# A vision block with routed experts: down products and q, k, v from fp16 halves, and a new order of the first pass

## The chip, the cores and the metric

The kernel runs on one core of one Trainium2 chip. The metric is the device time of one execution in microseconds. Three runs of the kernel before took 1051.25, 1058.82 and 1059.13 us, a median of 1058.82.

## The reference

The input x is [8, 512, 256, 4]. All arithmetic is fp32. B = 8 images, C = 256 channels, S = 512 tokens and one class token, 4104 rows in all.

```python
h = einsum('bhid,oi,od->bho', x, weighted_sum, weight)          # tokens
h = concat([cls_tok, h], axis=1)                                # [8, 513, 256]

z = layernorm(h)
q, k, v = (z @ w_qkv.T + b_qkv) split into 16 heads of 16
logits = einsum('bnhd,bngd->bnhg', q, k) * 256**-0.5            # heads attend to heads
att = einsum('bnhg,bngd->bnhd', softmax(logits), v)             # within one token
h = h + transpose(att, (0, 2, 1, 3)).reshape(b, n, c) @ w_out.T + b_out

z = layernorm(h)
p = softmax(z @ W_router); top 2 of 8 experts, weights normalized
y_e = (silu(z @ W_gate[e] + b_gate[e]) * (z @ W_up[e] + b_up[e])) @ W_out[e] + b_out[e]
h = h + sum over the two experts of weight_e * y_e              # M = 512 hidden
```

## The kernel before

There are three stages. The first pass (`attend_stage`) makes tokens, attention, the output projection and the router, and scatters each row's normalized values to the rows of its two experts in DRAM. The experts' stage (`expert_stage`) works through 40 tiles of 256 rows, and the last (`combine_stage`) adds two expert rows to each row of h.

**The first pass** holds rows in 33 tiles of 128; tile 32 (`CLS`) is the class tokens. They are taken in 17 groups g: the class tile alone, then pairs. A loop over i from -1 to 18 is a pipeline written out by hand, and each engine (a `@block` function) has its own copy of the loop, in which the helpers' order is the order of its queue. Waits on semaphores are what ties the engines; each engine works strictly in its order. In iteration i: the tokens of the pair i + 2 (`tokens`, 8 fp32 products of 256 columns a tile), transposes of z1 and q, k, v of group i + 1 (`transpose_z1`, `queries`, `keys`, `make_v`), and for group i the logits in 8 bursts of 4 blocks (`logits`; two bursts go together, one for each tile of the pair), then their maximum on VectorE (`largest`), the maxima turned by TensorE (`turn_max`) and split (`split_max`). The maxima go by DMA (`store_max`, SP) into the stacked q; with them the logits are made again (`keyed`), ScalarE takes the exponentials (`exponent`) and TensorE multiplies by v (`values`). The bursts use two banks in turn, so `logits(g, p)` waits for the maxima of all earlier bursts, and `keyed(g, p)` for the exponentials of the earlier ones. `reorder` on VectorE turns the stacked q and k into the layout of the bursts; the bursts of group i + 1 in the next iteration wait for it.

Behind the attention come, for a pair of tiles at a time, `transpose_att`, `project`, `residual` (adds to h and takes the statistics), and an iteration later `second_norm`, `transpose_z2`, the router product (`route` on TensorE), `copy_rl`, the halves of the rows (`row_high` on ScalarE, `row_low` on VectorE). The keys, the projection and the router product share one bank (`KY_BANK`), so `project` waits for `rl_read`, which `copy_rl` sets. For each image of four tiles `route` on VectorE makes the mask, `ranking` on TensorE counts, `weights_of` and `slots_of` on VectorE finish, and `scatter` on GpSimd writes 8 times. The ranking shares a bank with the transposes of z1, so `transpose_z1` waits for `rank_read` of every image routed in an earlier iteration. Which tiles are taken when stands in `att_tiles`, `z2_tiles` and `routed_in`.

The gate and up weights of the 8 experts are turned into two fp16 halves in the same loop: `load_gu` (SP), in even iterations `weight_size` (VectorE) and `weight_max` (GpSimd), in the odd ones `weight_scale` (VectorE), `split_high` (ScalarE), `split_low` (VectorE) and `store_gu` (SP), a 1 MB DMA to DRAM.

**The experts' stage** is a loop over tiles, the first 10 and the last ones written out, the others in a hardware loop of four tiles a round. The functions of the four engines name what they do by a lag: `at(-1)` is the next tile, `at(0)` the present, `at(1)` the one before. TensorE makes gate and up products for c = 0 to 3 from halves (high by high, high by low, low by high, L1479 to L1481), 48 products of 256 columns a tile, transposes the next tile's rows (L1512), and makes the down products in fp32 (`project`, L1490), 8 of 256 columns, each of which appears as two records. ScalarE takes the silu (L1415), scales the output rows (L1423) and copies the transposed rows (L1430); VectorE multiplies (L1457) and adds the bias to the output (L1447); GpSimd scatters the output (L1394). The down weights lie in fp32 in their own buffer, `down`, which the first pass uses as scratch.

## Time and profile before

| what | value |
|---|---|
| runs | 1051.25, 1058.82, 1059.13 us |
| profiled execution | 1048.48 us |
| its span | 1046.2 us |
| mean granted clock of TensorE | 0.922 |
| TensorE busy | 877.0 us (84%) |
| VectorE busy | 533.5 us (51%) |
| ScalarE busy | 365.6 us (35%) |
| GpSimd busy | 206.4 us (20%) |
| moved by DMA | 123.97 MB |

Times in the profile count from the start of the span. The first pass reaches to some 607 us, the experts' tiles run from 625 to 1000, and the rest is the combination. L numbers are lines of the kernel before. A timeline row has a start, a duration, the engine, the line, what was written and read, and a count where several instructions are merged; brackets hold the idle time before it and what ended that. TensorE's durations overlap, as products are pipelined: the distance between starts is what a product costs. VectorE's overlap by some 0.08 us too.

### The profile page before, as it was taken

The page shows a single profiled execution, that of the slowest core. Times are in us where ns is not written, and L with a number is a line of the kernel's source. Part 1 is how long each engine was busy: PE and PEld are TensorE (multiplying, and loading weights), DVE is VectorE, ACT ScalarE, POOL GpSimd, SP SyncE. Part 2 cuts the span into 40 slices and gives each one's busy share as a digit, 9 for nine tenths or more (in the row PEclk, how much of TensorE's full clock was granted, in tenths as well). Part 3 has the DMA queues.
Part 4 walks back from the last instruction along what each step waited for, and adds up shares of the span by engine and source line. Part 5 has one row for each costly group of instructions (what it writes and reads, how often), then busy time and mean ns, then how long its engine had stood idle before and what let it go on. Part 6 is the DMA issues. An engine that isn't in the chain of part 4 may idle for free. (4 is left out here: it accounts for less than half of the span.)

```text
span 1046.2 us, 20839 instructions
## 1 busy us (share of the span) xinstructions
PE 877.0 (84%) x6430; PEld 721.7 (69%) x6431; DVE 533.5 (51%) x1285; ACT 365.6 (35%) x695; POOL 206.4 (20%) x303
## 2 busy tenths in 40 slices
PE   4779999998989989899767519999999999999910
PEld 3557777776777867677546308888888888888810
DVE  5476766776768677676643332223233323233326
ACT  1123333433343433433322214444444444444400
POOL 2010101130412214022030431122222112222110
PEclk9789999999999999999776658999999999999965
DMA  5546463453635447353442145632111111111039
GB/s 173 143 105 174 111 189 77 125 172 106 213 92 156 124 117 213 96 150 75 89 165 91 41 164 216 213 110 62 52 50 55 55 51 57 51 58 52 13 116 366
DMA packets 143542, 123.97 MB, mean 118 GB/s; under 512 B 82968, under 2 KB 118079, under 8 KB 140272
## 3 DMA queue, kind: packets, MB, share of 16 engines
q1 hardware_dynamic: 132256, 101.97, 33.9%
q0 software_dynamic: 6976, 16.89, 4.6%
q10 hardware_dynamic: 4240, 4.20, 1.1%
q8 instruction: 41, 0.67, 0.3%
q14 instruction: 29, 0.24, 0.1%
HBM read 68.72 MB, written 42.58 MB: 106 GB/s over the span
## 5 line engine op out<-in xcount | busy, mean ns | idle before, releaser
L1457 DVE SCALAR_TENSOR_TENSOR hid<-bank,bu,sg 128x256 f32<-128x256 f32 x160 | 77.4, 484 | 210.9 <-ACT sg L1415 210.9
L1479 PE MATMUL bank<-zt,gu 128*128 128x256 f16 x640 | 175.9, 275 | 1.3 <-ACT zt L1430 1.3
L1481 PE MATMUL bank<-zt,gu 128*128 128x256 f16 x640 | 175.8, 275 | 0.0
L1480 PE MATMUL bank<-zt,gu 128*128 128x256 f16 x640 | 175.8, 275 | 0.0
L1490 PE MATMUL bank<-down,hid 128*128 x640 | 159.9, 383 | 0.0
L1415 ACT ACTIVATE sg<-bank,bg,inv_scale 128x256 f32<-128x256 f32 x160 | 90.2, 563 | 179.8 <-PE bank L1481 150.7
L1394 POOL DMA_INDIRECT expert_out<-yw,zg x80 | 78.8, 985 | 303.9 <-ACT yw L1423 291.7
L806 PE MATMUL bank<-vb,gu 128*128 128x96 f32 x1026 | 137.6, 285 | 0.5 <-ACT gu L644 0.5
L841 PE MATMUL bank<-gu 128*128 128x256 f32 x512 | 126.2, 387 | 12.7 <-DVE gu L1187 11.7
L806 PEld LDWEIGHTS bank<-vb,gu 128*128 128x128 f32 x1026 | 129.3, 199 | 6.9 <-issue 1.5
L1490 PEld LDWEIGHTS bank<-down,hid 128*128 128x128 f32 x640 | 112.2, 190 | 11.4
L841 PEld LDWEIGHTS bank<-gu 128*128 128x128 f32 x512 | 93.8, 192 | 25.8 <-DVE gu L1187 11.4
L1035 DVE TENSOR_REDUCE nmx<-bank 128x4 f32<-128x512 f32 (+1 forms) x129 | 82.6, 682 | 29.4 <-PE bank L762 29.0
L644 ACT ACTIVATE gu<-bank,att_scale 128x512 f32<-128x512 f32 (+1 forms) x129 | 81.3, 681 | 42.8 <-PE bank L762 42.8
L762 PE MATMUL bank<-gu 56*128 56x128 f16 (+1 forms) x1026 | 53.5, 225 | 39.2 <-DVE nmx L1035 22.9
L762 PEld LDWEIGHTS bank<-gu 56*128 56x128 f16 (+1 forms) x1026 | 30.3, 97 | 75.3 <-DVE nmx L1035 28.5
L1480 PEld LDWEIGHTS bank<-zt,gu 128*128 x640 | 63.1, 99 | 15.3
L563 POOL DMA_INDIRECT routed<-zx,slot x66 | 65.3, 989 | 31.0 <-issue 22.3
L1479 PEld LDWEIGHTS bank<-zt,gu 128*128 x640 | 63.1, 99 | 11.9 <-issue 3.1
L1481 PEld LDWEIGHTS bank<-zt,gu 128*128 x640 | 63.1, 99 | 7.7
L1154 DVE COPY gu<-zg 128x2048 f16<-128x2048 f16 x34 | 67.2, 2020 | 0.0
L1447 DVE SCALAR_TENSOR_TENSOR ye<-bank,inv_scale,bd 128x256 f32<-128x256 f32 x80 | 35.0, 480 | 62.2 <-PE bank L1490 62.2
(161 smaller groups left out, 1006.3 us busy)
## 6 DMA issues: line engine op xcount, KB each, us to landing
gu<-in_x_t SPq DMA_DIRECT2D x32, 512.0 KB, 6.5
zg<-hl SPq DMA_DIRECT2D x204, 64.0 KB
zg<-routed SPq DMA_DIRECT2D x40, 258.0 KB, 2.7
down<-in_w_gu SPq DMA_DIRECT2D x8, 1024.0 KB, 7.3
gu_halves<-gu SPq DMA_DIRECT2D x8, 1024.0 KB, 5.1
gu<-gu_halves SPq DMA_DIRECT2D x8, 1024.0 KB, 5.6
eo<-expert_out SPq DMA_DIRECT2D x8, 1024.0 KB, 13.9
v_dram<-vs SPq DMA_DIRECT2D x34, 128.0 KB, 3.2
```

The lines of the kernel that those rows point to most:

```text
L644: act.activation(prob[:, x % PR, :, :].rearrange("p j m -> p (j m)")[:, 0:cols], L_BANK[x % 2][:, 0:cols], ACT.Exp, scale=att_scale[:, :]) ...
L762: last[tau] = pe.matmul(L_BANK[(x + tau) % 2][:, j * P:(j + 1) * P], left[r, s, k, :], right[r, s, k, :], start=True, stop=True)
L806: last = pe.matmul(dst, prob[:, x % PR, j, :], pair, start=True, stop=True)
L841: last = pe.matmul(H_BANK[:, 0:C], xs[:, n % XR, c * P:(c + 1) * P], wtok[:, c, :], start=c == 0, stop=c == XC - 1)
L1035: dve.tensor_reduce(nmx[:, at_:at_ + blocks], L_BANK[x % 2][:, 0:blocks * P].rearrange("p (j m) -> p j m", j=blocks), AX.X, ALU.max, negat ...
L1394: pool.indirect_dma_start(out=expert_out[:, :], out_offset=bass.IndirectOffsetOnAxis(ap=zg[:, s, t, ROW - 1:ROW].bitcast(U32), axis=0), in ...
L1415: act.activation(sg[:, c, :], GU_BANK[c][:, 0:TR], ACT.Silu, scale=inv_scale[:, bass.ds(e, 1)], bias=bg[:, bass.ds(e * MC + c, 1)]).then_i ...
L1457: dve.scalar_tensor_tensor(hid[:, s % 2, c, :], GU_BANK[c][:, TR:2 * TR], bu[:, bass.ds(e * MC + c, 1)], sg[:, c, :], ALU.add, ALU.mult).t ...
L1479: pe.matmul(dst, hi, z_hi, start=k == 0, stop=False)
L1480: pe.matmul(dst, hi, z_lo, start=False, stop=False)
L1481: last = pe.matmul(dst, lo, z_hi, start=False, stop=k == KC - 1)
L1490: last = pe.matmul(Y_BANK[t][:, 0:C], hid[:, s % 2, c, t * P:(t + 1) * P], down[:, bass.ds(e * (MC * C) + c * C, C)], start=c == 0, stop=c ...
```

## The change

The change does two things.

**The experts' down products** are made from fp16 halves like the gate products. The down weights of an expert are loaded, measured, split and stored together with its gate and up weights (`GD` = 3072 columns instead of 2048, two maxima, two scales, two instructions where there was one). The hidden values are scaled by a power of two that is worked out once from the sizes of weights and biases (`bias_sizes` in iteration 2, a reduction on GpSimd in iteration 3, `hidden_scale` in iteration 16), and split into a high half on ScalarE and a low half on VectorE. Each fp32 product becomes three fp16 ones. The down products of c = 2 and 3 move into the next tile, behind its gate products of c = 0 and 1. The order on ScalarE and VectorE is changed to fit. The buffer `down` is gone, and its scratch lies in `gu`.

**The first pass**: z1 is split into halves (high on ScalarE in `z1_halves`, the rest on VectorE in `z1_rest`) and transposed in fp16; wqk and wv are halves made at the start; q, k and v are three fp16 products for one fp32 product. The output projection of a pair comes one iteration later (`att_tiles`: i - 4 for i - 3), and with it `z2_tiles`, and routing falls in even iterations. On TensorE the bursts of logits are spread between q, k, the token products and the first v product; the projection of the first tile stands in front of the keyed bursts, as does the second v product. VectorE's order is changed as shown.

The core of the diff:

```diff
 def att_tiles(i):
-    j = i - 3
-    return [] if j < 0 or i > LAST else [2 * j, 2 * j + 1] if i < LAST else list(range(2 * j, NT))
+    j = i - 4
+    if j < 0 or i > LAST:
+        return []
+    return list(range(2 * j, 2 * j + (4 if i == LAST - 1 else 2))) if i < LAST else list(range(2 * j + 2, NT))

 def z2_tiles(i):
-    j = i - 4
-    return [] if j < 0 else [2 * j, 2 * j + 1] if i <= LAST else list(range(2 * j, NT))
+    return att_tiles(i - 1)

 def routed_in(i):
-    if i == LAST + 1:
-        return [B - 1, B]
-    return [(i - 5) // 2] if i >= 5 and i % 2 else []
+    if i >= LAST:
+        return [B - 2] if i == LAST else [B - 1, B]
+    return [(i - 6) // 2] if i >= 6 and i % 2 == 0 else []
...
# ScalarE, first pass
+            def z1_halves(n):
+                u = nth(n)
+                act.wait_ge(z1_done, u + 1)
+                wait(act, z1t_done, u - 1)
+                act.activation(z1h[:, u % 2, 0:C], z1[:, u % 2, :], ACT.Copy).then_inc(z1_high, 1)
...
# TensorE, first pass
             def queries(g, c):
...
                 for k in range(KC):
-                    last = pe.matmul(QV_BANK[:, c * 2 * P:(c + 1) * 2 * P], wqk[:, k, 0, c, :], z1t[:, k, :], start=k == 0, stop=k == KC - 1)
+                    dst = QV_BANK[:, c * 2 * P:(c + 1) * 2 * P]
+                    pe.matmul(dst, wqk[:, k, 0, 0, c, :], z1t[:, k, :], start=k == 0, stop=False)
+                    pe.matmul(dst, wqk[:, k, 0, 0, c, :], z1t[:, KC + k, :], start=False, stop=False)
+                    last = pe.matmul(dst, wqk[:, k, 0, 1, c, :], z1t[:, k, :], start=False, stop=k == KC - 1)
...
-                rl_before = max(0, i - 4)
+                rl_before, rl_now = units_until(i), units_until(i + 1)
...
-                logits_of(1)
                 for c in range(2):
                     if early:
                         keys(i + 1, c, y_before, rl_before)
+                for n in ahead[0:1]:
+                    tokens(n, 0, 2)
+                logits_of(1)
+                for n in ahead[0:1]:
+                    tokens(n, 2, XC)
                 logits_of(2)
...
+                    make_v(i + 1, 0)
...
+                for n in z2s[0:1] if i < LAST else []:
+                    transpose_z2(n)
+                for n in ahead[1:2]:
+                    tokens(n, 0, 2)
+                logits_of(3)
+                for n in z2s[1:2] if i < LAST else []:
+                    transpose_z2(n)
+                for n in ahead[1:2]:
+                    tokens(n, 2, 5)
                 if todo:
                     turn_max(i)
+                for n in atts[0:1] if full else []:
+                    transpose_att(n)
+                for n in ahead[1:2]:
+                    tokens(n, 5, XC)
+                if i < LAST and z2s:
                     route(z2s, y_before, k_now)
...
                 else:
-                    keyed(i, 0)
+                    for n in atts[0:1]:
+                        project(n, k_now, rl_now)
+                    for n in atts[1:2]:
+                        transpose_att(n)
                     if early:
                         make_v(i + 1, 1)
+                    keyed(i, 0)
...
# VectorE, first pass: the order after copy_rl and row_low
-                for g in routed_in(i):
-                    route(g)
...
-                if i >= 0 and i % 2 == 0 and (e := i // 2) < E:
-                    weight_size(e)
-                if i >= 1 and i % 2 and (e := i // 2) < E:
-                    split_low(e)
-                for g in routed_in(i) if i <= LAST else []:
-                    weights_of(g)
+                else:
+                    for n in atts[0:1]:
+                        residual(n)
                 for n in ahead[1:2]:
                     layer_stats(n)
                     layer_norm(n)
                 if early:
                     copy_v(i + 1, 1)
+                if i >= 1 and i % 2 and (e := i // 2) < E:
+                    split_low(e)
+                if full:
+                    for g in routed_in(i):
+                        route(g)
+                    for n in atts[1:2]:
+                        residual(n)
+                if i >= 0 and i % 2 == 0 and (e := i // 2) < E:
+                    weight_size(e)
...
                     reorder(i + 1, qs1, q_stacked, qst, q_ordered)
+                if full:
+                    for g in routed_in(i):
+                        weights_of(g)
+                    for n in ahead[0:1]:
+                        z1_rest(n)
                 if early:
                     reorder(i + 1, ks1, k_stacked, kst, k_ordered)
                 if full:
-                    for n in atts:
+                    for n in atts[2:]:
                         residual(n)
+                    for n in ahead[1:2]:
+                        z1_rest(n)
                     for g in routed_in(i):
                         slots_of(g)
...
# experts' stage, ScalarE and VectorE
+                def hid_high(c):
+                    act.wait_ge(hid_done, n * MC + c + 1)
+                    apart(act)
+                    act.activation(hid16[:, s % 2, 0, c, :], hid[:, s % 2, c, :], ACT.Copy, scale=hid_scale[:, bass.ds(e, 1)]).then_inc(hid_hi_done, 1)
+                def hid_low(c):
+                    dve.wait_ge(hid_hi_done, n * MC + c + 1)
+                    dve.scalar_tensor_tensor(hid16[:, s % 2, 1, c, :], hid[:, s % 2, c, :], hid_scale[:, bass.ds(e, 1)],
+                                             hid16[:, s % 2, 0, c, :], ALU.mult, ALU.subtract).then_inc(hid_lo_done, 1)
# experts' stage, TensorE
-                def project(c):
-                    pe.wait_ge(hid_done, n * MC + c + 1)
+                def project(n_, s_, e_, c):
+                    pe.wait_ge(hid_lo_done, n_ * MC + c + 1)
...
+                        pe.matmul(Y_BANK[t][:, 0:C], h_hi, w_hi, start=c == 0, stop=False)
+                        pe.matmul(Y_BANK[t][:, 0:C], h_hi, w_lo, start=False, stop=False)
+                        last = pe.matmul(Y_BANK[t][:, 0:C], h_lo, w_hi, start=False, stop=c == MC - 1)
...
+                for c in range(2):
+                    if at(0):
                         gate_up(c)
+                    if at(1):
+                        project(n1, s1, e1, MC - 2 + c)
+                if at(0):
+                    gate_up(2)
                 if ts := at(-1):
...
                 if at(0):
-                    project(MC - 2)
-                    project(MC - 1)
+                    gate_up(3)
+                    project(n, s, e, 0)
+                    project(n, s, e, 1)
```

## Rows read from the trace of the kernel before

**Rows 1.** Windows: us, then busy time (x instructions) per engine, clock, DMA share, GB/s.

```profile
700.00:900.00 200.00, 200.00 (x1567) 173.27 (x1565) 60.86 (x131) 87.15 (x152) 41.63 (x43) 1.00 0.18 55
...
6.00:500.00 494.00, 436.67 (x3145) 349.19 (x3145) 343.26 (x810) 171.87 (x346) 90.11 (x170) 0.98 0.51 138
```

**Rows 2.** Timeline of TensorE, one expert tile: start, us, what, in us.

```profile
703.81 0.27 PE L1479 MATMUL bank<-zt,gu 128*128 128x256 f16 x1
...
707.74 1.03 PE L1490 MATMUL bank<-down,hid 128*128 x4
...
708.61 0.27 PE L1479 MATMUL bank<-zt,gu 128*128 128x256 f16 x1
...
709.92 1.03 PE L1490 MATMUL bank<-down,hid 128*128 x4
...
711.23 1.95 PE L1490 MATMUL bank<-down,hid 128*128 x8
...
713.01 0.27 PE L1479 MATMUL bank<-zt,gu 128*128 128x256 f16 x1
```

**Rows 3.** Timeline of ScalarE in the same tile.

```profile
708.06 0.56 ACT L1415 ACTIVATE sg<-bank,bg,inv_scale 128x256 f32<-128x256 f32 x1 [0.75 <-DVE hid L1457]
...
711.43 1.02 ACT L1430 ACTIVATE zt<-bank 128x1024 f16<-128x1024 f16 x1 [0.64 <-PE bank L1512]
```

**Rows 4.** Timeline of TensorE in the first pass, with the wait before in brackets.

```profile
99.00 0.27 PE L780 MATMUL bank<-id,nmx 128*32 128x128 f32 x1 [0.41 <-DVE nmx L1035]
...
105.02 1.10 PE L831 MATMUL bank<-wv,z1t 128*128 128x256 f32 x4 [0.24 <-DVE vs L1049]
...
399.78 0.44 PE L749 MATMUL bank<-id,z 128*128 128x128 f32 x2 [0.62 <-DVE count L1143]
...
409.97 0.27 PE L780 MATMUL bank<-id,nmx 128*32 128x128 f32 x1 [0.24 <-DVE nmx L1035]
...
416.51 0.40 PE L762 MATMUL bank<-gu 58*128 58x128 f16 x8
...
418.26 0.40 PE L762 MATMUL bank<-gu 58*128 58x128 f16 x8 [0.29 <-ACT gu L644]
...
429.70 0.38 PE L749 MATMUL bank<-id,z 128*128 128x128 f32 x2
...
464.21 0.44 PE L749 MATMUL bank<-id,z 128*128 128x128 f32 x2 [0.62 <-DVE count L1143]
```

**Rows 5.** Timeline of VectorE, iterations 12 and 13.

```profile
408.53 1.29 DVE L1035 TENSOR_REDUCE nmx<-bank 128x4 f32<-128x512 f32 x2 [0.96 <-PE bank L762]
...
410.27 0.28 DVE L1042 TENSOR_SCALAR mxs<-bank 32x128 f16<-32x128 f32 x1 [0.45 <-PE bank L780]
...
414.88 0.17 DVE L1096 COPY rl<-bank 128x16 f32<-128x16 f32 x1 [0.34 <-PE bank L866]
...
447.65 0.37 DVE L1103 MAX8 top<-rl 128x8 f32<-128x8 f32 x4
...
449.42 2.35 DVE L1172 SCALAR_TENSOR_TENSOR gu<-down,gmax,gu 128x2048 f16<-128x2048 f32 x1
```

**Rows 6.** Groups by line and form, 0 to 545 us: count, busy, mean ns.

```profile
L1154 DVE COPY gu<-zg 128x2048 f16<-128x2048 f16 x34 | 67.2, 2020 | 0.0
...
L1158 DVE TENSOR_REDUCE gmax<-down 128x1 f32<-128x2048 f32 x8 | 18.2, 2276 | 0.0
```

**Rows 7.** Window 500 to 510, and TensorE's gap in it.

```profile
500.00:510.00 10.00, 5.41 (x33) 4.00 (x33) 6.34 (x15) 4.28 (x9) 0.00 (x0) 0.68 0.28 66
...
504.34 0.61 PE L762 MATMUL bank<-gu 56*128 56x128 f16 x8 [3.28 <-DVE nmx L1035]
```

**Rows 8.** GpSimd beside VectorE at 588; its issues in the experts' stage.

```profile
588.17 1.09 POOL L563 DMA_INDIRECT routed<-zx,slot  x1 [0.19 <-issue]
...
588.45 1.41 DVE L1091 SCALAR_TENSOR_TENSOR zx<-z,zx 128x256 f16<-128x256 f32 x4
...
L1394 POOL DMA_INDIRECT expert_out<-yw,zg x80 | 78.8, 985 | 303.9 <-ACT yw L1423 291.7
```

394 lines of the change are left out of this document (235 added, 159 removed).

## The prediction

> **What bounds the kernel now.** I read the busy time by windows first. In the experts' stage TensorE is busy for 200.00 us of 200 at a granted clock of 1.00; in the first pass it is busy for 436.67 of 494 us, VectorE for 343.26 [rows 1]. So the experts are bound by TensorE alone, and the first pass by TensorE with gaps that another engine makes.
>
> Next the timeline of one expert tile. A tile starts at 703.81 and the next at 713.01: 9.20 us [rows 2]. Twelve fp16 products of 256 columns take from 708.61 to 709.92, 0.109 each. A down product in fp32 is two records; four records take from 707.74 to 708.61, 0.218 each, so 0.436 a product. The tile adds up: 48 × 0.109 = 5.23, eight fp32 products 2 × 0.87 + 1.78 = 3.52, and 0.45 for the transposes. ScalarE and VectorE work beside it [rows 3].
>
> Then the timeline of the first pass. I count its iterations i by their first product of z1: iteration 12 runs from 399.78 to 429.70 (29.9 us), iteration 13 to 464.21 (34.5) [rows 4]. Even iterations hold no routing in the kernel before and are all about as long as that; odd ones, with routing and a weight split, take 33.2 to 34.5, the longest of them shown. Last, VectorE's own order there [rows 5], its long steps [rows 6], what the clock did after a gap [rows 7], and a GpSimd issue beside VectorE [rows 8].
>
> **The experts' stage.** Eight fp32 products become 24 fp16 ones of the same shape as the gate products: 24 × 0.109 = 2.62 in place of 3.52 [rows 2], −0.90 a tile, 40 tiles: **−36.0**. A tile would take 8.30. What could take it back is the chain behind the gate products: silu, product, high half (ScalarE), low half (VectorE). I walk it with 0.56 for a silu and 1.02 for the copy of zt [rows 3], 0.35 to 0.42 for a half (as the four low halves of rows that take 1.41 [rows 8]) and 0.15 for each change of engine. The gate products of c = 0 end 1.31 into the tile, the low half 0 is there at 3.9, wanted at 7.0; low 1 at 6.05, wanted 7.65; low 2 at 8.05, wanted 9.6; low 3 at 9.9, wanted 11.6, since products 2 and 3 are moved into the next tile. The copy of zt ends at 7.1, wanted at 8.3: the smallest slack, 1.2. ScalarE holds 5.8 us of work and VectorE 4.2, both under 8.3. So the added 4 + 4 halving steps cost nothing as long as TensorE covers them; uncovered they would be some 3 us a tile. The last tile's products 2 and 3 stand bare, +0.5. The weight DMAs carry the same bytes (1.5 MB an expert, in one instead of two) and are issued a tile or more ahead. Sum of the stage **−35.5**.
>
> **The first pass, TensorE.** q, k and v are 12 fp32 products a group, 5.23 us, and become 36 at 0.109: 3.92, −1.31. The z1 transposes turn from two fp32 to four fp16, −0.1 each. Against that, ScalarE's copy of them carries 512 half-width columns in place of 256: nothing shows it; bounds are 0.38 (no dearer) and 1.02 (the 1024-column zt copy [rows 3]), I take 0.60, midway by columns. TensorE waits for two of them: +0.4.
>
> **VectorE.** New on it are two z1 remainders (0.35 each, like [rows 8]), 1024 more columns for the size of the weights (2.276 for 2048 [rows 6], so +1.15, in even iterations) and for their low half (2.35 before [rows 5], +1.15, odd). The routing (from 447.65 to 449.42, 1.8 [rows 5], and 2.1 for weights and slots) moves from odd to even. Added up, VectorE's work comes to 26.8 in an even iteration and 24 in an odd one, where it was 21 and 27.
>
> Now the order. Burst products are spread between q, k and token products, and max steps (1.29 a pair [rows 5]) follow them, so VectorE now waits for TensorE in between: the turned maximum, at 10.2 of iteration 12 [rows 4], comes at 12.8. From there to the copy of the router's logits VectorE needed 4.6 (410.27 to 414.88 [rows 5]): 17.4. The first projection stands on TensorE right behind the router product and shares its bank, so it waits for that copy from 15.5 to 17.5. Queued behind it are v's second half and all of the keyed bursts: those start at 19.45 instead of 16.7 [rows 4], and from the first to the second TensorE waits 1.75 for the exponentials, as now (416.51 to 418.26), with no v product left to fill it. TensorE is done at 31.05 in an odd iteration. VectorE, from 17.4: wait for the projection 1.5, residual 1.1, statistics and norm 2.0, v 0.3, routing 1.8, residual 1.1, size of weights 3.35, first reordering 1.95 ([rows 6], less the overlap), weights of the router 1.25, remainder 0.35, second reordering 1.95, remainder 0.35, slots to the count 0.4. That is 34.8, and the next iteration's transposes wait for that count. An odd one has split 3.45 in place of 7.6 us of this and ends with TensorE. **Even 34.8, odd 31.05.**
>
> Iterations 6 to 14: 5 × 34.8 + 4 × 31.05 = 298.2 against 285.4 (5 × 29.92 and four odd ones of 33.9 on average), **+12.8**. The others, walked the same way:
> - to 1: the halving of wqk and wv adds 6 us to VectorE, mostly under the wait for tokens; then the size of weights stands before the reordering that the first bursts of iteration 1 need: +3.5.
> - 2: the bias split lies between turned maximum and v copy (99.00 to 105.02 [rows 4]) and v's second half now stands ahead of the keyed bursts, 5.5 us bare, less what is saved: +4.5.
> - 3: no projections yet, 26.6 for 30.5: −3.9. 4: −1.0. 5: no routing, 31.3 for 33.6: −2.3.
> - 15: routing gone, no tokens: −2.5. 16: four projections, scales of the hidden halves, later start of the keyed bursts: +3.8. 17: four second norms beside a DMA wait: +1.1.
>
> First pass **+16.0**, both −19.5. The store and load of weights (3 MB an iteration pair, was 2) are issued 3 us ahead of an even iteration and done before its stacks are read; I cost them at nothing, up to 3 us per even iteration if they pushed the stores of the maxima behind 19.45. On SP and POOL nothing else is moved ahead of what is waited for; bias sizes on POOL (0.4) lie in iteration 3's slack.
>
> The profiled run took 1048.48 for a span of 1046.2; with −19.5 it gives 1029.0. The median of the runs shown is 10.3 above it. Since runs scatter by 10 us, I put the sum on the mean of the three and the profiled one, 1054.4: **1035**.
>
> **A rule against the change.** While GpSimd issued an indirect DMA at 588.17 that took 1.09, VectorE did four low halves from 588.45 in 1.41, undisturbed [rows 8]. The Trainium skill (SBUF — State Buffer, SBUF: two separate sides) says that a VectorE operation with two SBUF inputs and a GpSimd operation reading SBUF lock each other out for a whole instruction. By that rule the 160 new low halves could be held. By the rule the stage would lose the 12 us of rival D; by the row it loses none.
>
> **Rivals.**
> - A, better: VectorE's late block is covered, since small waits move. Then every iteration from 6 to 14 is bound as the odd ones: −18.7 against the forecast, and iterations 0 to 2 lose nothing, −8: 1054.4 − 46.2 = **1008**. For it: VectorE is idle for 5 us before 17.4. Against: the count is at the end of its queue.
> - B: the gap at the end of an even iteration (31.4 to 34.8) drops the clock. A gap of 3.28 at 504.34 stands in a window of mean clock 0.68 [rows 7], so some 6.4 us at the lower level of 1.2 GHz; half of it, 3.2, is lost in the next iteration's opening, which TensorE sets. Five times, +16: **1051**. In iteration 13 gaps of 1.2 and 1.4 left it at 1.00.
> - C, slower: the same drop in every full iteration, place the 2.0 us wait for the first projection together with the wait of the keyed bursts. Price 3.2 × 11 = 35: **1070**. It decides against the change from the sixth drop on (19.5 / 3.2).
> - D: in the experts' stage, the low halves wait for GpSimd, two issues of 0.985 a tile [rows 8]. Low 3 comes at 11.9 instead of 9.9, wanted at 11.6, 0.3 a tile: +12, **1047**.
> - E: the fp16 down products don't run at 0.109 because their addresses are computed in two operands. The gate products have two computed addresses for three products and do run so; at 0.13 the gain is 16 us: **1055**.
>
> **Numbers.** Forecast 0.37, A 0.29, B 0.14, C 0.10, D 0.04, E 0.03, else 0.03. Under 1% (10.5 us) a change can't be told from none here. Faster: nearly all of the forecast, and A, 0.66. Slower: C and some of the rest, 0.13. Same: B, D, E and the forecast's upper end, 0.21. Range: half of A up to B and the unknown copies and DMAs, 1004 to 1060.
>
> **What would show it.** An expert tile of 8.3 with TensorE at 200 of 200; down products of c = 2 and 3 behind the next tile's gates without idle time. In the first pass an idle stretch of TensorE of 2 us ahead of the first projection released by VectorE's copy of the logits, even iterations longer than odd ones by 3 to 4 us, TensorE's first transposes then released by the count. Wrong would be: even iterations at 31 or less (A), a clock under 1.00 between 100 and 500 us (B, C), idle time ahead of down products (D).

## The result, and the profile after

The changed kernel takes **1104.75 us** (median of four runs, 1098.75 to 1109.49) against 1055.03 for the kernel before beside it: a ratio of 1.046, 95% interval 1.041 to 1.051. The forecast was 1035, the range 1004 to 1060. The change makes the kernel slower, by more than even rival C said (1070). Executions of one kernel fall into a faster and a slower state: every ratio here is of runs in the faster one, the medians and ranges beside it are of all runs, and the profiled runs of experiments 1 and 13 were in the slower one.

Where the time went is read from three marks. The first gate product of the experts starts at 706.75 instead of 627.35: the first pass is 79.4 us longer (forecast +16.0). From the first gate product to the last it is 346.6 instead of 367.6: −21.0 (forecast −35.5). Behind that, +1.6. Together +60.0, which is the difference of the spans, 1106.2 and 1046.2.

Of the 63.4 us by which the first pass misses its forecast, 13.2 come up to iteration 1, 7.7 in iteration 2, 8.1 in 3, 3.0 in 4, 6.1 in 5, 22.8 in 6 to 14 and 2.5 behind.

The windows of the kernel after, with the columns of [rows 1]: us, busy time of TensorE, its weight loads, VectorE, ScalarE, GpSimd, then the mean granted clock.

```profile
720.00:900.00 180.00, 175.44 (x1665) 153.59 (x1663) 95.62 (x209) 120.81 (x230) 40.42 (x41) 1.00 0.28 92
6.00:500.00 494.00, 395.86 (x2897) 317.19 (x2898) 325.32 (x739) 166.11 (x323) 105.48 (x138) 0.86 0.47 133
```

In the experts' stage TensorE is no longer busy for all of the time, and in the first pass the granted clock is 0.86 where [rows 1] had 0.98. Summed over its records, the lower level of 1.2 GHz covers 151 us between the first z1 products and those of iteration 15; before, it was 24. A product takes twice as long there, so the 127 us more cost at most 63 us, an estimate for the case that TensorE sets the pace in all of them. The timeline of TensorE after, iteration 12 and the opening of 13 (start, us, what, and in brackets the wait before it and what ended that):

```profile
459.79 0.39 PE L792 MATMUL bank<-id,gu 128*128 128x128 f16 x4
...
477.27 0.28 PE L903 MATMUL bank<-bo_parts,ones 3*128 3x256 bf16 x1 [1.38 <-DVE rl L1151]
...
481.16 0.40 PE L805 MATMUL bank<-gu 58*128 58x128 f16 x8 [1.35 <-ACT gu L670]
...
494.48 0.60 PE L792 MATMUL bank<-id,gu 128*128 128x128 f16 x4 [3.01 <-DVE count L1198]
...
497.31 0.42 PE L859 MATMUL bank<-gu,wqk 128*128 128x256 f16 x1
497.53 0.42 PE L860 MATMUL bank<-gu,wqk 128*128 128x256 f16 x1
...
514.41 0.28 PE L903 MATMUL bank<-bo_parts,ones 3*128 3x256 bf16 x1 [1.39 <-DVE rl L1151]
514.62 1.74 PE L905 MATMUL bank<-wo,attt 128*128 128x256 f32 x4
...
531.32 0.39 PE L792 MATMUL bank<-id,gu 128*128 128x128 f16 x4
```

Iteration 12 takes 34.7, iteration 13 takes 36.8. All three waits of the walk are there: for the logits' copy, for the exponentials, for the count. Behind the 3.01 the fp16 products of q stand 0.21 apart, where [rows 2] gives 0.109; and four records of the projection at 514.62 (two fp32 products) take 1.74, where the same four at 477.48, in iteration 12, took 1.13. The window of that opening, next to the one behind it:

```profile
494.50:501.30 6.80, 5.87 (x36) 4.01 (x37) 4.33 (x17) 2.03 (x4) 3.44 (x6) 0.50 0.54 134
501.30:514.00 12.70, 11.59 (x83) 8.79 (x81) 7.70 (x18) 6.18 (x11) 7.08 (x9) 1.00 0.59 189
```

The Trainium skill (TensorE: Matmul & The Clock Gate, HAM oscillation — how this bites in real kernels) describes a kernel whose TensorE waits for data between its stretches of work and begins each of them throttled. By that, the wait at the end of iteration 12 is paid twice, and the trace agrees: 3.01 us idle and then 6.8 us at a granted clock of 0.50.

At the start, GpSimd after (the kernel before has the pow of L546 at 4.91 with 0.59, and the all-reduce at 13.07):

```profile
4.46 0.29 POOL L590 CAST id<-id 128x128 f16<-128x128 f32 x1 [3.66 <-DMA id<-in_ident]
4.70 1.80 POOL L591 MEMSET zg<- 128x2048 f16 x1
...
9.49 4.11 POOL L562 TENSOR_TENSOR rstd<-rstd,half 128x1 f32<-128x1 f32 x1
19.37 0.42 POOL L596 PARTITION_ALL_REDUCE mags<-mags  x1 [5.77 <-issue]
```

The cast waits for a DMA, the memsets and the pow shift behind it, and the all-reduce on which the q, k, v weights hang is 6.3 us later. It starts 4.4 us after VectorE's last size is there (14.95).

### The profile page after: what moved, and what is told of

Its sections match the earlier page's. It is cut to its first block and busy times, and to the rows that moved or that the text cites. A ratio compares the mean times of both kernels' runs of the same rounds, so it can differ in the third digit from the quotient of the medians.

```text
span 1106.2 us, 23001 instructions
## 1 busy us (share of the span) xinstructions
PE 879.8 (80%) x7020; PEld 722.8 (65%) x7021; DVE 643.2 (58%) x1521; ACT 463.1 (42%) x896; POOL 252.0 (23%) x304
## 5 line engine op out<-in xcount | busy, mean ns | idle before, releaser
L849 PE MATMUL bank<-vb,gu 128*128 128x96 f32 x1026 | 157.0, 317 | 0.6 <-ACT gu L670 0.6
L849 PEld LDWEIGHTS bank<-vb,gu 128*128 128x128 f32 x1026 | 149.6, 229 | 8.4 <-issue 3.8
L893 PE MATMUL bank<-gu 128*128 128x256 f32 x512 | 127.6, 390 | 13.8 <-DVE gu L1266 13.2
L1574 DVE SCALAR_TENSOR_TENSOR hid<-hid,hid_scale 128x256 f16<-128x256 f32 x160 | 77.2, 482 | 84.5 <-ACT hid L1530 84.5
L1530 ACT ACTIVATE hid<-hid,hid_scale 128x256 f16<-128x256 f32 x160 | 81.3, 508 | 64.4 <-DVE hid L1569 63.0
L805 PE MATMUL bank<-gu 56*128 56x128 f16 (+1 forms) x1026 | 57.6, 238 | 41.5 <-ACT gu L670 21.7
L1636 PE MATMUL bank<-gu,hid 128*128 x320 | 87.3, 273 | 1.5 <-DVE hid L1574 1.4
L1637 PE MATMUL bank<-gu,hid 128*128 x320 | 87.3, 273 | 0.0
L1638 PE MATMUL bank<-gu,hid 128*128 x320 | 87.2, 273 | 0.0
L1622 PEld LDWEIGHTS bank<-zt,gu 128*128 x640 | 62.7, 98 | 28.4 <-issue 20.9
L805 PEld LDWEIGHTS bank<-gu 56*128 56x128 f16 (+1 forms) x1026 | 32.6, 102 | 72.3 <-ACT gu L670 24.9
L560 POOL TENSOR_SCALAR rstd<-mv 128x1 f32<-128x1 f32 x33 | 8.1, 246 | 286.1 <-DVE mv L1064 285.8
```

The lines of the kernel that those rows point to most:

```text
L805: last[tau] = pe.matmul(L_BANK[(x + tau) % 2][:, j * P:(j + 1) * P], left[r, s, k, :], right[r, s, k, :], start=True, stop=True)
L849: last = pe.matmul(dst, prob[:, x % PR, j, :], pair, start=True, stop=True)
L893: last = pe.matmul(H_BANK[:, 0:C], xs[:, n % XR, c * P:(c + 1) * P], wtok[:, c, :], start=c == 0, stop=c == XC - 1)
L1530: act.activation(hid16[:, s % 2, 0, c, :], hid[:, s % 2, c, :], ACT.Copy, scale=hid_scale[:, bass.ds(e, 1)]).then_inc(hid_hi_done, 1)
L1622: pe.matmul(dst, hi, z_hi, start=k == 0, stop=False)
L1636: pe.matmul(Y_BANK[t][:, 0:C], h_hi, w_hi, start=c == 0, stop=False)
```

## The experiments

Ratios are against runs of the kernel before on the same chip; the changed kernel's is 1.046. "Low" is the length of the stretches at the lower granted clock (1.2 GHz). Iterations are counted as in the prediction.

**1. The new experts alone.** The kernel before with the new experts' stage, sizes and halves of the down part:

```
-down product: hid (fp32) x down (fp32)      first pass: order and products of before
+down product: 3 fp16 products of halves     weight_size, split_low: + 1024 columns; gu_halves 1.5 MB
```

> The first pass keeps the order and the fp32 products of the kernel before; the experts' stage is that of the changed kernel, and with it the weights' down part is sized and halved in the first pass (1024 more columns in each even and each odd iteration on VectorE). If the whole loss lies in the redone order (theory: VectorE's long even tail and the first projection's wait make gaps, and gaps lower the clock), this kernel has a first pass within 6 us of before's (627 us to the first gate product) and is faster than before by the 19.6 us that the changed kernel gained behind that point, so 15 to 20 us. Rival: the extra 1.15 us of VectorE an iteration is itself what lowers the clock; then the first pass is 25 us or more longer than before's and the kernel is no faster than before.

1069.4 us (1052.8 to 1091.4), ratio 1.006 (0.996 to 1.015): the same as before. The stage gains 19.9 us (347.7), and the first gate product stands at 671.4, 44 us later than before; but the profiled run took 1074.1, and by the ratio, 6 us over before's with 20 gained in the stage, the first pass loses some 24 us in the runs that it is taken from, just under the rival's 25. So the rival holds in the main: even the old order loses when the down parts are added. Up to iteration 15 the profiled run is 36 us later, of which the clock can explain at most 26 (low 75 us, before 24).

**2. GpSimd's cast moved back.**

```
 pool.partition_all_reduce(mags ...)
+pool.wait_ge(consts, 16); pool.tensor_copy(id16, id32)
 pool.memset(vb ...)
```

> The changed kernel with one move: GpSimd's cast of the identity to fp16 goes from ahead of its two memsets to behind the all-reduce of the weight sizes. Theory (order on GpSimd): the all-reduce, now shown at 19.4 us, comes at about 13, the first z1 products at 23 to 24 instead of 29.7, and the kernel is 5 to 7 us faster than the changed one, since nothing in front of iteration 0 absorbs it. Rival (VectorE's halving of the q, k weights sets the start): the first z1 products move by under 2 us and so does the end. Second rival: the 6 us are gained and given back by iterations 0 and 1, which wait for the stored maxima.

1096.1 us, ratio 1.041 (1.035 to 1.047), an interval that overlaps the changed kernel's, so the gain is shown at the start alone. The first z1 products come at 24.6 instead of 29.7. GpSimd there:

```profile
5.34 0.59 POOL L562 TENSOR_TENSOR rstd<-rstd,half 128x1 f32<-128x1 f32 x1
14.05 0.44 POOL L594 PARTITION_ALL_REDUCE mags<-mags  x1 [8.13 <-DVE mags L1272]
```

The pow is back at 0.59 and the all-reduce follows VectorE's sizes at once. 5.0 of the 8.3 us of the late start were the cast's place. The other 3.3 stay with VectorE's work on the q, k, v weights, sizes and halves, which was not taken apart.

**3. The even iterations' gap filled.** In `tensor`, at the end of iterations 6, 8, ... 14:

```
+pe.wait_ge(v_copied, k_now)
+27 x pe.matmul(QV_BANK[:, 0:C], z1t[:, 0, 0:P], wv[:, 0, 0, :])     # read by nobody
```

> The changed kernel with 27 more fp16 products of 256 columns, whose results nobody reads, at the end of iterations 6, 8, 10, 12 and 14, in the 3.0 us in which TensorE waits for VectorE's count. They are in an idle stretch and take 2.9 us. Theory (a gap of TensorE lowers the granted clock at the opening of the next iteration): the low stretch of 6.8 us at the start of iterations 7, 9, 11, 13, 15 is gone, odd iterations take 33.5 us or less instead of 36.8, even ones stay at 34.7, and although TensorE does 13.5 us more work the kernel is 10 to 18 us faster than the changed one. Rival (odd iterations are long for their own reasons, the projection's wait and VectorE's split): odd iterations stay within 1 us of 36.8 and the time stays within 3 us or grows by up to 3.

1089.5 us, ratio 1.034 (1.027 to 1.040): more work, and about 13 us faster than the changed kernel by the ratios. The filler, and then the windows of iterations 13 and 12:

```profile
485.87 3.11 PE L939 MATMUL bank<-wv,gu 128*128 128x256 f16 x27
...
489.10:520.20 31.10, 27.07 (x231) 22.17 (x232) 23.56 (x52) 15.37 (x28) 16.12 (x20) 1.00 0.64 179
...
454.40:489.10 34.70, 30.59 (x269) 25.13 (x267) 24.96 (x68) 12.60 (x27) 3.62 (x5) 1.00 0.35 105
```

Iteration 13 takes 31.1 at a clock of 1.00 (forecast 31.05) and iteration 12 its 34.7 as before the filler. Iterations 9 and 11 keep a low stretch of 6.8 and take 34.3 and 34.4 instead of 36.6 and 36.7. The theory holds for the opening of the odd iterations; not for 8 and 10, which grow to 36.0 and 37.7 with longer low stretches than before. The short waits can still lower the clock.

**4. Sizes from 64 columns.**

```
-cols in (slice(0, GU), slice(GU, GD))
+cols in (slice(0, 64), slice(GU, GU + 64))
```

> The changed kernel, but the size of an expert's weights is taken from 64 columns of each part instead of all 3072 (the scale of the halves is then only approximately that of the whole): 3.3 us less on VectorE at the end of each even iteration from 0 to 14. Theory: even iterations fall from 34.7 to about 31.4, no gap of over 1 us stands ahead of the next iteration, and odd ones fall from 36.8 to 31 to 33, since their first low stretch goes; together 25 to 45 us faster than the changed kernel. Rival (the queue of VectorE is not what ends even iterations): under 8 us gained. Rival on the clock (low stretches come from the projection's wait alone): even iterations gain their 3.3 us, odd ones stay at 36.8; 15 to 20 us.

1074.3 us, ratio 1.021 (1.015 to 1.027), some 27 us less than the changed kernel. Iterations 6 to 14, even and odd, take 31.2 to 31.6 where no low stretch falls in them, and 33.1, 34.5 and 33.1 (6, 11 and 13) where one does. Iteration 10:

```profile
375.80:407.40 31.60, 27.59 (x241) 22.56 (x238) 22.46 (x71) 12.60 (x27) 1.95 (x5) 1.00 0.48 133
```

The end of VectorE's queue sets the even iterations, and the gap it opens sets the odd ones.

**5. The redone first pass alone**, with the weights' gate and up part only and the old experts' stage:

```
-gu_in, gu16, gu_halves: GD columns;  hidden_scale, bias_sizes;  fp16 down products
+gu_in, gu16, gu_halves: GU columns;  down loaded as fp32;       fp32 down products
```

> The other half alone: the changed kernel's first pass (order, q, k, v from halves, GpSimd's order), but sizes, halves and transfers of the weights' gate and up part only, and the experts' stage of the kernel before with its fp32 down products. Its experts take 9.20 us a tile. Theory (the two parts meet: VectorE's 1.15 us more in each iteration makes the gaps long enough for the clock, and 3 MB of weights an iteration pair hold up the stacks): undisturbed iterations take 33.6 (even) and 31.0 (odd), low stretches are fewer than in the changed kernel, the first pass ends 25 to 45 us ahead of the changed kernel's 706.7, and the whole is 0 to 20 us faster than the changed kernel. Rival (the redone order loses by itself): the first pass ends within 15 us of 706.7, and the whole is 5 to 20 us slower than the changed kernel.

1107.1 us, ratio 1.050 (1.044 to 1.056). First gate product at 686.5, stage 366.6. Between the theories: without the down parts the first pass is 20 us shorter, but still 59 longer than before's, with 127 us low up to iteration 15. The redone pass loses by itself, and the new experts gain no more than their preparation costs.

**6. Weights fetched later**, in experiment 1's kernel:

```
-load_gu(e) at the end of odd iterations
+load_gu(e) behind stack_low(k) of even iterations
```

> Experiment 1 (first pass of before, new experts) with one move on the DMA queue: the 1.5 MB of the next expert's weights are fetched behind the first group of stacks and maxima of an even iteration instead of ahead of them. Theory (the 3 MB of store and load in a row hold up the stacked q, k and the maxima of even iterations): the waits of TensorE for the stored maxima at iterations 2, 3 and 6 (2.49, 1.32 and 2.15 us there) fall by half or are gone, iteration 6 takes 30 to 32 instead of 39.9, low stretches between 100 and 500 us fall from 48 us to under 20, and the median comes down by 10 to 25 us, below before's. Rival (VectorE's longer work is what delays the maxima, not the transfers): the waits stay and the time stays within 8 us of experiment 1.

1101.5 us, ratio 1.044 (1.038 to 1.051): some 40 us worse than experiment 1 by the ratios. VectorE's waits there (us in total, times, longest):

```profile
DVE gmax L1171 <- DMA gu<-in_w_down: 47.7, 7, 7.6
```

In the old order the size of the weights stands in the middle of VectorE's queue. The later load made VectorE wait 6.8 us each time, and residuals and logits behind it. This does not tell what the bytes cost; experiment 12 asks that again.

**7. One fetch a tile on TensorE's queue.**

```
-e1 = expert(pe, n1)
+e1 = last_e if same else expert(pe, n1)      # the register of the tile before
```

> The changed kernel, but TensorE's queue fetches one expert's number from memory a tile instead of two: the number of the tile before is kept in its register, and only the first tile of each turn of the loop fetches both. Theory (two fetches at a tile's start take longer than TensorE's queue of work covers): three of four tiles in the loop take 8.30 to 8.35 instead of 8.60 to 8.70, the fourth stays at about 9.1 or falls by the same 0.3, and the experts' stage shrinks from 346.7 by 8 to 14 us. Rival (the low halves come late from VectorE, which the two fetches only precede): tiles stay at 8.6 or more.

TensorE's queue in the kernel before fetches one number a tile; the second is new in the change. 1089.9 us, ratio 1.033 (1.026 to 1.039); the stage is 338.9 instead of 346.6, −7.7, and the whole some 14 us faster than the changed kernel by the ratios. Three of four tiles in the loop are 8.31, the fourth, at the turn of the loop, 9.17. In the changed kernel they are 8.6 to 8.7 and 9.15, with waits like these two at a tile's first gate products:

```profile
898.86 0.28 PE L1622 MATMUL bank<-zt,gu 128*128 128x256 f16 x1 [0.68 <-DVE hid L1569]
...
916.19 0.28 PE L1622 MATMUL bank<-zt,gu 128*128 128x256 f16 x1 [0.16 <-issue]
```

**8. All gaps filled.**

```
+12 products ahead of the first projection (i 4 to 15), behind pe.wait_ge(v_copied, k_now - 1)
+12 products behind keyed(i, 0) (i 0 to 15);  27 at the end of even i from 6
```

> The changed kernel with fp16 products that nobody reads in all three idle places of TensorE: 27 at the end of iterations 6, 8, 10, 12, 14 (2.9 us), 12 ahead of the first projection of iterations 4 to 15 (1.3 us, beside the wait for VectorE's copy of the logits) and 12 behind the first keyed bursts of iterations 0 to 15 (1.3 us, beside the wait for the exponentials). Theory (each stretch at the lower clock follows a gap of TensorE): no low stretch from iteration 5 to 14, even iterations 34.7, odd ones 31.2 to 31.5, and gates start 15 us or more before experiment 3's 690.4. Rival (low stretches come from gaps only when they are near 3 us; the short ones do nothing): low stretches of odd iterations stay as in experiment 3 and the time is that of experiment 3 within 4 us.

1103.1 us, ratio 1.043 (1.036 to 1.051). Low stretches from iteration 5 to 14 fall to 10 us in all, nearly as the theory said, but even iterations take 37.1 to 38.7:

```profile
339.91 1.48 PE L939 MATMUL bank<-wv,gu 128*128 128x256 f16 x12 [2.34 <-DVE vs L1115]
```

My filler waits for v's first copy, which comes later than the logits' copy that it was to bridge, so it pushed the projection back by over 2 us. Iterations 9 and 11 still fell to 33.6. A filler must start where the wait starts.

Iterations 2 and 3 have only the filler behind the first keyed bursts, beside a wait of 1.35. They fall from 38.0 and 34.7 to 34.1 and 30.4, low from 20.5 and 13.7 to 6.8 and 3.4; iteration 1, with the same filler, stays at 37.7. Iteration 3 of the changed kernel and of this one:

```profile
143.60:178.30 34.70, 29.28 (x208) 24.52 (x207) 20.02 (x38) 12.23 (x20) 3.69 (x5) 0.80 0.62 174
```

```profile
142.40:172.80 30.40, 25.90 (x219) 20.42 (x219) 19.97 (x39) 12.23 (x20) 3.74 (x5) 0.94 0.56 146
```

So a short wait can lower the clock too, where others of 1.2 and 1.7 us stand just ahead of it.

**9. Four mends of the changed kernel.**

```
 cast as in 2;   e1 as in 7, its remaining fetch behind gate_up(0)
+weight_size(part 0) behind second_norm, weight_size(part 1) behind copy_rl      # even i >= 2
+bias_sizes(), split_bias() behind copy_v(3, 1)                                  # i == 2
```

> The changed kernel with four mends, each read from an earlier trace. (a) GpSimd's cast behind the all-reduce (experiment 2: -8.6 us). (b) The sizes of the weights are no longer one block of 3.4 us at the end of VectorE's even iterations: the gate and up part (2.26 us) goes behind the second norms, where VectorE waits 2.4 us for burst products, the down part (1.1 us) behind the copy of the logits, where it waits 1.4 us for the projection. (c) In iteration 2 the sizes of the biases and the split of the output bias go behind the second copy of v. (d) In the experts TensorE's queue fetches one expert's number a tile, and at the turn of the loop the second one only behind the first gate products. Theory: (b) even iterations 31.2 to 31.8 and the 3.0 us gap gone, so that odd ones are 31 to 33; (c) -3 to -5 us in iteration 2; (d) all tiles 8.30 to 8.35, gates' stage 331 to 334 us instead of 338.9 in experiment 7. Together 1045 to 1058 us. Rival (the short gaps of 1.2 to 1.4 us lower the clock just as well): odd iterations stay at 34 or more, 1065 to 1080. Rival to (d): the fourth tile keeps 9.1, stage 339.

1064.1 us, ratio 1.004 (1.000 to 1.008), above the 1045 to 1058 that I expected. The gap of 3.0 us is gone, and iterations 7, 9 and 11 take 31.2 with no low stretch. The even ones miss the 31.2 to 31.8: 33.0 without a low stretch, 36.9 and 37.1 (8 and 10) with low stretches of 6.8. In 8 to 14 the first part's size waits 2.6 to 3.4 us for its load, with the maxima behind it. Iterations 1 to 3 are as long as ever (37.4, 35.8, 34.2), so the rival on the short gaps has its share. The fourth tile keeps 9.0 (stage 336.8), so the mend at the turn of the loop gained 2 us only.

**10. The bursts back in their old places**, on top of 9:

```
 queries; logits(1); keys; logits(2); tokens(a, 0..4); logits(3); ...
```

> Experiment 9 with the burst products back where the kernel before had them: the second pair behind the q products, the third behind the k products, the fourth behind four of eight token products. Theory (spreading them made VectorE wait 4.4 us between its maxima, so the turned maximum comes at 12.8 instead of 10.2 and the logits' copy, the first projection and the keyed bursts are all late): the turned maximum at 10.5 to 11.5, the waits of 1.2 to 1.4 us for the second v half, the stored maxima and the projection fall under 0.5 us, low stretches in iterations 1 to 4 fall from some 18 us each to under 8, and the kernel is 10 to 25 us faster than experiment 9. Rival (VectorE is full, so the products only wait for their bank instead): no iteration changes by more than 1 us, the time by more than 5.

1098.3 us, ratio 1.039 (1.035 to 1.044). The turned maximum comes at 12.8 to 16 in most iterations and at 19 to 21 in four, not at 10.5, and TensorE waits up to 5.6 us for the bursts' bank. VectorE ahead of such a wait:

```profile
248.94 2.29 DVE L1215 TENSOR_REDUCE gmax<-gu 128x1 f32<-128x2048 f32 x1 [3.23 <-DMA gu<-in_w_down]
```

The size that I had moved forward waits for its load, with the maxima behind it, as it does in experiment 9 (12.7 us in all there, 11.2 here); in iterations 6, 8 and 14 the turned maximum then comes at 20 and the iteration takes 42. But in iterations 4, 7, 9 and 11, where no size waits, it comes at 14.0 to 14.3, later than experiment 9's 12.8 to 13.0. So the theory fails, as in this order the old places do not bring the maxima forward; the rival fails too, as iterations change by more than 1 us. What the spreading costs in the old order of VectorE stays open.

**11. The old order, mended.** Experiment 1 with the down part's size behind the last reordering, the bias work moved and the fetches as in 9:

```
+weight_size(e, (1,)) behind reorder(ks1)
```

> Experiment 1 (order and fp32 products of before in the first pass, new experts) with three mends: the down part's size goes behind VectorE's last reordering of an even iteration, where it waits for the projection; the sizes of the biases and the bias split behind the second v copy of iteration 2; the experts' fetches as in experiment 9. Theory (in experiment 1 VectorE's 1.15 us more in the middle of even iterations delayed the maxima and with them TensorE, and the gaps lowered the clock): even iterations back to 29.9 to 30.2, the first pass within 12 us of before's 627, experts 36 us shorter: 1028 to 1040 us, faster than before by 1 to 2.5%. Rival (the transfers of 3 MB, or the low half in odd iterations, are enough to open the gaps): waits for stored maxima and low stretches between 100 and 500 us stay, 1050 us or more.

1053.7 us (1039.2 to 1068.3), ratio 0.992 (0.987 to 0.996). Most iterations are within 1.6 us of before's lengths; 6 and 8 are not, and take 40.4 and 40.5. The wait in iteration 6 and its window:

```profile
232.64 0.40 PE L772 MATMUL bank<-gu 58*128 58x128 f16 x8 [2.80 <-DMA gu<-mxs]
...
213.00:253.40 40.40, 36.53 (x216) 29.83 (x217) 22.17 (x43) 11.45 (x24) 11.44 (x17) 0.79 0.52 149
```

**12. The transfers split.** Experiment 11, and on the DMA queue:

```
 odd i:  store_gu(e), load_gu(e+1)                 # gate and up part, 2 MB
+even i: store_down(e), load_down(e+1)             # 1 MB, behind the stacks and store_max
```

and one fetch a tile on VectorE.

> Experiment 11 with the down parts of the weights' store (0.5 MB) and load (0.5 MB) moved on the DMA queue from the end of an odd iteration to behind the stacks and maxima of the next even one, so that 2 MB stand ahead of the stacks as in the kernel before, and with VectorE fetching one expert's number a tile like TensorE. Theory (the 3 MB in a row delay the stacked k and the maxima): the waits of TensorE for the stored maxima in iterations 6 and 8 (2.80 and 2.93 us) fall under 1 us, the low stretches of 17 us there are gone, these iterations take 30 to 31.5 instead of 40.3, and the median falls from 1053.7 to 1030 to 1042. Rival (it is the low half on VectorE in odd iterations that makes the maxima late, not the bytes): the waits stay over 2 us and the time within 8 us of 1053.7. In the experts the fourth tile falls from 8.98 to 8.3 to 8.5, 5 us in all, if VectorE's second fetch is what held the low half at the turn of the loop.

**1029.5 us** (1027.0 to 1034.6), ratio **0.973** (0.970 to 0.977): faster than both kernels. The window of iteration 6:

```profile
213.60:243.50 29.90, 28.66 (x216) 23.20 (x217) 21.89 (x43) 11.33 (x24) 10.56 (x14) 1.00 0.69 202
```

29.9 instead of 40.4 for the same work, with VectorE's steps up to the maxima in the same places. So 3 MB in a row ahead of the stacks delay the stored maxima, and behind the wait of 2.8 us a stretch of 17.1 us at the lower clock takes another 7.7. The fourth tile is 8.42 and the stage 332.1: VectorE's second fetch was the rest of the turn of the loop. The first gate product is at 643.5, still 16 later than before: 10 of it up to iteration 15, nearly all in odd iterations, which have VectorE's longer low half, and 6 behind.

**13. v's second half behind the keyed bursts**, on top of 9, with VectorE's fetch as in 12:

```
-make_v(i + 1, 1); keyed(i, 0)
+keyed(i, 0); make_v(i + 1, 1)
```

> Experiment 9 with v's second half behind the first keyed bursts in full iterations, where the kernel before had it, and with VectorE fetching one expert's number a tile. Theory (in iterations 1 to 3 three gaps follow within 5 us, for v's copy 1.2, for the maxima 1.0 to 3.0 and for the exponentials 1.35, and together they lower the clock): the waits for v's copy and for the exponentials are gone or under 0.4 us, low stretches in iterations 1 to 3 fall from 24, 17 and 14 us to under 10 each, those iterations from 37.4, 35.8 and 34.2 to 30 to 33, and the kernel is 8 to 18 us faster than experiment 9. Rival (the wait for the maxima takes up what the others leave, so the gap stays one of 3.5 us): low stretches and iterations 1 to 3 as in experiment 9, the time within 5 us of 1064.

1054.1 us; its four runs spread from 1035.4 to 1058.7, too far for a ratio, and the profiled one took 1052.3. In iterations 1 to 3 the rival holds: the wait for the maxima took up the others (3.0 to 3.7 us in one), low stretches stay at 22.6, 17.1 and 13.7, lengths at 36.7, 34.5 and 34.6 (experiment 9: 23.8, 17.1 and 13.7; 37.4, 35.8 and 34.2). On the whole kernel it tells nothing.

**14. q, k, v from halves in the old order**, on top of 12:

```
+z1_halves on ScalarE, z1_rest on VectorE, 36 fp16 products for 12 fp32 ones
```

> Experiment 12 (old order, new experts, mended transfers) with the other half of the redone pass: q, k and v from fp16 halves, z1's halves on ScalarE and VectorE (behind the first reordering and behind the first residual), GpSimd's cast behind the all-reduce. Order of bursts, projections and residuals as before. Theory (the order loses the time, the halves are neutral or better): undisturbed even iterations 28.6 to 30.5 against 29.9, the start 3 us later than before's 21.3, no new low stretches, 1020 to 1038 us, within 8 us of experiment 12. Rival (the halves make TensorE idle where it was covered, 1.3 us less work an iteration before waits that do not move): waits for the maxima and logits grow by 1.3 us in each iteration, low stretches come back in iterations 1 to 8, and it is 15 to 40 us slower than experiment 12.

1039.8 us, ratio 0.987 (0.981 to 0.993): some 14 us slower than experiment 12 by the ratios. Undisturbed even iterations are 29.2 instead of 29.9, half of the 1.31 us by which the products are shorter, but odd ones are 35.9 to 37.1 instead of 34.5 to 35.7, the first keyed bursts come 4.4 us later (a wait of 8.6 us instead of 3.0 in iteration 0), and low stretches come to 58 us instead of 34. Neither side as written; nearer to the rival: the halves lose here too.

**15. The early wait filled**, on top of 13:

```
+if 1 <= i <= 4: pe.wait_ge(v_copied, k_now - 1); 18 products ahead of keyed(i, 0)
```

> Experiment 13 with 18 fp16 products that nobody reads in front of the first keyed bursts of iterations 1 to 4, where TensorE waits 3.0 to 3.7 us for the stored maxima (they start 1.2 us into the wait, behind v's first copy, and take 2.0 us). Theory (the clock): low stretches of iterations 2 to 4 fall from 17.1, 13.7 and 6.8 to under 4 us, these iterations from 34.5, 34.6 and 32.0 to 28 to 31.5, 8 to 15 us in all, although TensorE does more. Rival (the maxima are late for VectorE's and the queue's reasons, and the clock is only low beside that): these iterations change by under 1 us or grow.

1043.5 us, ratio 0.988 (0.984 to 0.992). Iterations 1 to 3 of experiment 13, then of this one:

```profile
64.10:100.80 36.70, 32.76 (x208) 26.59 (x207) 21.58 (x39) 12.23 (x20) 3.77 (x5) 0.69 0.55 171
100.80:135.30 34.50, 30.34 (x208) 25.16 (x207) 22.66 (x45) 9.30 (x18) 2.20 (x5) 0.75 0.23 57
135.30:169.90 34.60, 29.18 (x208) 24.46 (x207) 20.13 (x38) 12.23 (x20) 3.99 (x5) 0.80 0.62 176
```

```profile
64.10:94.20 30.10, 27.37 (x224) 21.60 (x223) 21.66 (x40) 12.23 (x20) 4.05 (x5) 0.89 0.43 122
94.20:123.90 29.70, 25.20 (x225) 20.31 (x225) 21.54 (x44) 9.30 (x18) 2.42 (x5) 1.00 0.53 154
123.90:152.40 28.50, 25.08 (x226) 20.34 (x226) 20.80 (x41) 12.23 (x20) 3.95 (x5) 1.00 0.58 134
```

17.5 us less in three iterations, with more products on TensorE and the same on VectorE. (Experiment 9 has the long iterations too, so this does not hang on experiment 13's profiled run.) The clock goes from 0.69, 0.75 and 0.80 to 0.89, 1.00 and 1.00. Iterations 4 and 5, with 35.7 and 35.9 for 32.0 and 31.6, give part of it back: in iteration 4 VectorE's size waits 6.3 us for its load (in the whole pass 27.3, in experiment 13 16.3). A gain of the whole kernel is not shown, as one run of experiment 13 took 1035.4, less than every run of this one.

**16. The tail filled**, on top of 12: fp32 products in the waits of iterations 15 and 16.

```
+i == 15: 9 ahead of logits(3);  i == 16: 7 ahead of logits(1), 3 ahead of logits(2) and (3);  2 or 3 around the maxima
```

> Experiment 12 with fp32 products of 256 columns that nobody reads in TensorE's waits of iterations 15 and 16: nine ahead of the fourth pair of bursts of iteration 15 (a wait of 4.2 us), seven ahead of the second pair of iteration 16 (3.3 us), two or three in each of the waits of 0.9 to 1.8 us around the turned maximum and the first keyed bursts. Theory (the clock again): the granted clock stays at 2.4 GHz from 515 to about 575 us where experiment 12 shows 46 us of low stretches, iterations 15 and 16 become 5 to 12 us shorter, and the kernel comes to 1017 to 1025 us. Rival (those iterations are bound by VectorE's maxima, not by TensorE's speed): the clock is up and the time stays within 3 us of 1029.5. Second rival: the fillers end later than the waits and cost 3 to 8 us.

1028.7 us, ratio 0.971 (0.966 to 0.977). From iteration 15's first product to the first gate product, experiment 12 and then this one:

```profile
503.90:643.50 139.60, 81.04 (x451) 61.12 (x450) 63.34 (x241) 33.59 (x71) 34.63 (x48) 0.61 0.33 106
```

```profile
507.20:638.30 131.10, 83.34 (x521) 62.23 (x520) 63.32 (x241) 33.48 (x71) 34.45 (x48) 0.75 0.36 115
```

The stretch is 8.5 us shorter in the profiled runs, but the two medians differ by 0.8 us and the intervals overlap: a gain of the whole is not shown.

## Why the prediction was wrong

**The walk held where the clock did.** The turned maximum at 12.8 (measured 12.8 to 13.0), the logits' copy at 17.4 (17.3), z1's copy at 0.60 (0.60), even iterations at 34.8 (34.7), odd ones at 31.05 (31.1 in experiment 3). The wait for the first projection was 1.4 instead of 2.0. With 34.7 and 31.2, iterations 6 to 14 come to 298.3 against a forecast of 298.2. They took 321.0.

**The step that failed is the clock.** The sum priced every wait at its own length, and put the drop in clock behind a wait at nothing; it stood only in rivals B (0.14) and C (0.10), at 3.2 us each. "In iteration 13 gaps of 1.2 and 1.4 left it at 1.00" was true of the kernel before, and it is true of iteration 12 after, with waits of 1.38 and 1.35; it is no rule. Behind the 3.01 us at the end of iteration 12 the opening of 13 has 6.8 us at the lower clock, as B said (6.4), and behind the waits of 1.39 and 1.35 further on it has another 6.8, as C said. B and C were each priced about right (filling the long gap took 9 and 11 from 36.6 and 36.7 to 34.3 and 34.4, and without the second stretch 31.2 is left: 2.4 and 3.2 us) and came together, in iterations 9, 11 and 13: 13.7 us low and 5.6 us lost in iteration 13.

The drop also reaches where neither rival looked, iterations 0 to 3: iteration 3, with a forecast of −3.9, took +4.2. Experiments 3, 8 and 15 show the cause by adding work to TensorE: the whole 13 us faster in 3, iteration 3 shorter by 4.3 us in 8, iterations 1 to 3 by 17.5 us in 15. How much of the 63.4 us is clock was not measured as one sum.

**"On SP and POOL nothing else is moved ahead of what is waited for" was wrong.** The diff moves the cast of the identity ahead of two memsets and the pow. It cost 5.0 us at the start (experiment 2), which the sum had not at all; the forecast for all up to iteration 1 was +3.5, the measurement +16.7.

**The experts: the product's price was right, the sequencer's was missing.** Where no fetch shows, a tile takes 8.31, as forecast: three of the first tiles in the changed kernel, most in experiment 7. In the loop they took 8.6 to 8.7 and 9.15: the change has TensorE's queue fetch a second expert's number each tile, and puts VectorE's second fetch, which the kernel before has too, between the steps that make the halves; no term of the sum held either. Experiments 7, 9 and 12 give 14.5 us back, 9.8 by TensorE's and 4.7 by VectorE's, and the stage then stands at 332.1. That this equals the forecast's 367.6 − 35.5 is luck in part: the first tile of experiment 12 is 9.44 long where it was 12.05, which the sum did not have, and the end of the last tile lies behind the mark. Rivals D and E did not occur. A half took 0.48 us on VectorE and 0.51 on ScalarE, not 0.35 to 0.42; under TensorE's 8.31 a tile this cost nothing.

**The transfers, "costed at nothing, up to 3 us per even iteration".** In the old order the 3 MB cost 10.5 us in iteration 6 (experiments 11 and 12), 2.8 of it the wait itself. In the changed order experiment 5, with 2 MB and less on VectorE, is 20 us shorter up to the gates; how that divides was not taken apart.

**GpSimd against VectorE.** The row on which I set the rule aside [rows 8] showed an indirect DMA, and those did not disturb VectorE. The start may show the rule at work: the pow, 0.59 long in experiment 2, takes 4.11 beside VectorE's eight products with two SBUF inputs,

```profile
10.41 2.74 DVE L1266 TENSOR_TENSOR gu<-gu 128x256 f32<-128x256 f32 x8
```

and ends within 0.5 us of them. The Trainium skill (SBUF — State Buffer, SBUF: two separate sides) says that of such a pair the one that starts first has the port for its whole instruction; by the rows the pow starts first, at 9.49, so they do not bear the rule out as they stand, and GpSimd's spans are rough. No experiment tested it. In the experts' stage nothing was held, as the row had said: the 160 low halves take between 0.473 and 0.486 us, beside 80 issues of GpSimd.

**Two slips that change nothing.** The lower end of the range, 1004, lies below rival A's 1008 and not at half of it, and 19.5 / 3.2 is 6.1, so C decides from the seventh drop on.

What stays open: what the new order costs by itself (experiments 9 and 14 stand at ratios of 1.004 and 0.987, but differ in the transfers, the place of the size and VectorE's fetch too), what GpSimd did in the 4.4 us between VectorE's last size and its all-reduce, and why waits of 1.35 to 1.4 us lower the clock in one iteration and not in the next.

## What to carry to other kernels

A wait of TensorE is to be priced with what the clock loses behind it: behind a wait of 2.8 us another 7.7 were lost here (experiments 11 and 12), behind one of 3.0 another 2.4 in iterations 9 and 11 (experiment 3), and waits of 1.2 to 1.7 us close together did such harm in some iterations (experiment 8, iteration 3) and none in others. So work is worth moving off TensorE only while what feeds it keeps up, and idle products in a gap that can't be closed are a cheap test of whether the clock is the cause, if they start when the wait starts. In a diff, every queue is compared line by line, the fetches of loop variables and the casts at the start too: the second fetches on two queues, one of them new and one moved, cost 14.5 us here, and the cast 5.0. What is sent in bulk goes behind the small transfers that somebody waits for.

## What the runs showed that was not expected

- The same products, in the same order, took 40.4 us or 29.9 for one iteration, depending on a wait of 2.8 us (experiments 11 and 12).
- Twelve products that nobody reads, beside a wait of 1.35 us, made iteration 3 shorter by 4.3 us (experiment 8).
- Runs of one kernel spread far, and the granted clock with them: 1052.8 to 1091.4 us at clocks of 0.910 to 0.876 (experiment 1) and 1039.2 to 1068.3 at 0.909 to 0.884 (experiment 11), against 1027.0 to 1034.6 at 0.916 to 0.910 with the transfers split (experiment 12). That the waits of 2.8 us are what makes the spread is not shown.
- A second fetch of a number on TensorE's queue costs 0.3 to 0.4 us in a tile of 8.3 (experiment 7). The tile at the turn of the hardware loop takes 9.17 with two fetches on both queues there, 8.9 with TensorE's second one moved back (experiment 9), and 8.42 with VectorE's gone too (experiment 12).
